# Chain layer of a graph network: the first term of the sum made by ScalarE from f's bank instead of by GpSimd from f's two parts

**Profiler page.** One profiled execution on the slowest core, in us unless ns is written; L12 is line 12 of the kernel. 1 busy time (PEld: TensorE's weight loads), 2 busy tenths in 40 slices (PEclk: granted clock), 3 DMA queues, 4 the chain that ended last, 5 costly groups with the idle time before them and its releaser, 6 DMA issues.

```text
span 318.3 us, 5768 instructions; the slowest of 8 cores (315.5 to 318.3 us)
## 1 busy us (share of the span) xinstructions
PE 293.1 (92%) x2116; PEld 274.9 (86%) x2116; DVE 215.7 (68%) x473; ACT 168.2 (53%) x359; POOL 123.4 (39%) x214
## 2 busy tenths in 40 slices
PE   2699898979989899999999999999999999989990
PEld 1588797868979899999999999989998998878990
DVE  0679289768997775368764437684797569964463
ACT  2679759787666342124532202497269873643332
POOL 0243627226648500015840001435133423866633
PEclk9999999999999999999999999999999999999996
DMA  7999999981000000000000000000000000000032
GB/s 154 279 349 321 307 309 332 309 275 63 2 1 2 0 2 0 2 0 2 1 2 0 2 0 2 0 2 2 2 0 3 0 0 3 0 0 2 16 151 100
DMA packets 6845, 23.85 MB, mean 75 GB/s; under 512 B 672, under 2 KB 1056, under 8 KB 6560
## 3 DMA queue, kind: packets, MB, share of 16 engines
q1 hardware_dynamic: 4608, 15.08, 15.4%
q0 software_dynamic: 2208, 8.39, 8.6%
HBM read 21.37 MB, written 2.10 MB: 74 GB/s over the span
## 4 chain that ended last, share of the span: by engine, by line
PE 56%; DVE 17%; DMA 12%; issue 5%; POOL 4%; ACT 3%; SPq 1%; DVEq 0%; POOLq 0%; ACTq 0%
PE product_ps L561 33%; DMA stage_adj<-in_adj_rows 8%; PE x_ps L494 6%; PE product_ps L611 6%; DMA adj<-in_adj_t 4%; DVE y L1083 2%; PE product_ps L494 2%; DVE mixed L1050 2%; DVE y L1079 2%; PE logit_ps L508 2%; PE product_ps L508 2%; PE turn_ps L451 2%; DVE xt_lo L971 2%; PE x_ps L631 1%; DVE stats L1097 1%
## 5 line engine op out<-in xcount | busy, mean ns | idle before, releaser
L561 PE MATMUL product_ps<-f_hi,adj 128*128 128x256 f32 x640 | 158.0, 287 | 3.0 <-DVE side L1029 1.1
L561 PE MATMUL product_ps<-f_lo,adj 128*128 128x256 f32 x640 | 155.1, 283 | 0.0
L561 PEld LDWEIGHTS product_ps<-f_hi,adj 128*128 128x128 f32 x640 | 122.6, 192 | 4.9 <-DVE side L1029 1.5
L561 PEld LDWEIGHTS product_ps<-f_lo,adj 128*128 128x128 f32 x640 | 122.8, 192 | 0.0
L1231 POOL TENSOR_SCALAR rstd<-mean_var 128x2 f32<-128x2 f32 x32 | 8.6, 268 | 129.8 <-DVE mean_var L1102 129.0
L785 ACT ACTIVATE x<-y,shift,rstd 128x256 f32<-128x256 f32 x63 | 34.4, 593 | 43.9 <-POOL shift L1237 43.9
L685 ACT ACTIVATE xt_hi<-turn_ps 128x512 fp32r<-128x512 f32 x24 | 14.0, 594 | 42.6 <-PE turn_ps L451 42.6
L1015 DVE SCALAR_TENSOR_TENSOR f_lo<-product_ps,norms,f_hi 128x256 fp32r<-128x256 f32 x40 | 19.2, 480 | 25.4 <-ACT f_hi L873 25.1
L873 ACT ACTIVATE f_hi<-product_ps,norms 128x256 fp32r<-128x256 f32 x32 | 14.5, 471 | 34.9 <-PE product_ps L561 34.9
L1029 DVE SCALAR_TENSOR_TENSOR side<-product_ps,norms,side 128x256 f32<-128x256 f32 x48 | 22.6, 475 | 9.7 <-PE product_ps L561 9.7
L494 PE MATMUL x_ps<-w_hi,xt_hi 128*128 128x512 f32 (+1 forms) x64 | 24.5, 383 | 4.0 <-DVE w_lo L1108 3.8
(11 more groups left out here) (126 smaller groups left out, 598.4 us busy)
## 6 DMA issues: line engine op xcount, KB each, us to landing
stage_adj<-in_adj_rows SPq DMA_DIRECT2D x16, 512.0 KB, 11.2
adj<-in_adj_t POOLq DMA_DIRECT2D x8, 512.0 KB, 10.0
adj<-in_adj_t POOLq DMA_DIRECT2D x2, 2048.0 KB, 18.3
x<-in_x SPq DMA_DIRECT2D x4, 512.0 KB, 7.6
stage_adj<-in_weights SPq DMA_DIRECT2D x1, 1024.0 KB, 6.4
out<-x SPq DMA_DIRECT2D x1, 1024.0 KB, 3.9
out<-x SPq DMA_DIRECT2D x3, 256.0 KB, 2.9
gate<-in_weights SPq DMA_DIRECT2D x1, 512.0 KB, 7.7
```

Of the source, the lines that this page charges most:

```text
L561: last = nc.tensor.matmul(product_bank(step, stage, t), block, f, start=(m == 0 and part is f_hi), stop=(m == T - 1 and part is f_lo))
```

**Starting point.**

| what | value |
|---|---|
| median of 3 runs (lowest to highest) | 320.96 us (320.57 to 321.19) |
| the profiled execution's own time | 320.19 us |
| its span on the slowest core (cores: 315.5 to 318.3) | 318.3 us |
| busy: PE, PEld, DVE | 293.1, 274.9, 215.7 us |
| busy: ACT, POOL | 168.2, 123.4 us |
| place 2, first products with its weight | from 90.24 us of the span |

**Reference program.**

```python
def _L1_gnn_ref(h, adj, W, conv_w, conv_b):
    h_trans = jnp.einsum('bni,oi->bno', h, W)
    row_sum = adj.sum(axis=2, keepdims=True) + EPS
    adj_norm = adj / row_sum
    curr = h_trans
    out = conv_w[0] * curr
    for k in range(1, K):                      # K = 4
        curr = jnp.einsum('bnm,bmo->bno', adj_norm, curr)
        out = out + conv_w[k] * curr
    out = out + conv_b[0]
    return jnp.where(out >= 0, out, LEAKY_SLOPE * out)

x = _layernorm(x + _L0_gnn_ref(x, adj, ...))
x = _layernorm(x + _L1_gnn_ref(x, adj, L1_gnn_W, L1_gnn_conv_w, L1_gnn_conv_b))
x = _layernorm(x + _L2_gnn_ref(x, adj, ...))
x = _layernorm(x + _L3_gnn_ref(x, adj, ...))
```

**Patch.** In place 2 alone, ScalarE writes `side[:, t, :]` from the PSUM bank of f, as tap 0 times the bank plus the bias, right ahead of the copy to `f_hi` of the same tile. GpSimd leaves its two operations per pair out there; place 3 is as before. The signal that the first term is there, `pool_side`, is renamed `side_made` and is raised by ScalarE after every second tile in place 2.

```diff
+FIRST_TERM_BY_SCALAR = 2
...
-        pool_side = signal("pool_side", {CHAIN: PAIRS, LAST: PAIRS})
+        side_made = signal("side_made", {CHAIN: PAIRS, LAST: PAIRS})
...
                         nc.scalar.activation(side[:, t, :], x_bank(step, t)[:, D:2 * D], ACT.Copy)
+                    if step.place == FIRST_TERM_BY_SCALAR:
+                        if t == 0:
+                            act.wait_ge(load_small, 16)
+                        if t % 2 == 0:
+                            side_free(step, t)
+                        done = nc.scalar.activation(side[:, t, :], x_bank(step, t)[:, 0:D], ACT.Identity,
+                                                    scale=taps[:, 0:1], bias=taps[:, TAPS:TAPS + 1])
+                        if t % 2 == 1:
+                            done.then_inc(side_made.sem, 1)
                     high_part(step, t)
...
                 if stage == 0 and t % 2 == 0:
 
-                    dve.wait_ge(pool_side.sem, pool_side.at(step, t // 2 + 1))
+                    dve.wait_ge(side_made.sem, side_made.at(step, t // 2 + 1))
...
                 nc.gpsimd.tensor_tensor(pair(side, u), pair(f_hi[:, b].bitcast(F32), u), pair(f_lo[:, b].bitcast(F32), u),
                                         ALU.add).then_inc(pool_h.sem, 1)
-                pool.wait_ge(pool_h.sem, pool_h.at(step, u + 1))
+                pool.wait_ge(pool_h.sem, u + 1)
                 pool.sem_inc(waits_apart, 1)
                 nc.gpsimd.tensor_scalar(pair(side, u), pair(side, u), taps[:, 0:1], taps[:, TAPS:TAPS + 1], ALU.mult,
-                                        ALU.add).then_inc(pool_side.sem, 1)
+                                        ALU.add).then_inc(side_made.sem, 1)
...
-                    if step.layer == CHAIN:
+                    if step.layer == CHAIN and step.place != FIRST_TERM_BY_SCALAR:
                         first_term(step, u)
```

More of the change, by code:

```diff
@@ L991, in read_out @@
                     if t % 2 == 0:
-                        dve.wait_ge(pool_side.sem, pool_side.at(step, u + 1))
+                        dve.wait_ge(side_made.sem, side_made.at(step, u + 1))
                         y_free(step, u)
@@ L1267, in biased @@
                     last = nc.gpsimd.tensor_tensor(side[:, t, :], xs[step.slot][:, t, :], last_bias[:, :], ALU.add)
-                last.then_inc(pool_side.sem, 1)
+                last.then_inc(side_made.sem, 1)
             nc.gpsimd.memset(identity[:, :], 0.0).then_inc(identity_steps, 1)
```

**Forecast.** TensorE was taken as busy nearly all the time in the first graph's chain layer, with one removable pause: 320.96 - 1.07 is 319.9, with a tenth left for a late release, 320.0 us; range 319.3 to 320.8.

**Effect.** The kernel needs nearly the same time, 0.43% less.

| | before | after |
|---|---|---|
| median of 7 runs (lowest to highest) | 320.57 us (320.31 to 321.49) | 319.3 us (318.66 to 320.02) |
| ratio after / before, 95% interval | | 0.9957 [0.9942, 0.9973] |
| profiled execution, its span | 320.19, 318.3 us | 320.02, 318.1 us |
| busy POOL, ACT | 123.4, 168.2 us | 112.2, 171.3 us |

A forecast was written before the change was run, and what follows sets the result against it.

The forecast's parts named there:

- TensorE's one pause: Near the end of the chain layer's first product in the first graph: 0.96 us pause plus 0.11 slow start, 1.07 us in all.
- held up by 0.98 us: VectorE's residual, second operation: 1.67 us beside GpSimd's additions against 0.69 with GpSimd idle; without them, release at about 107.1.
- A tenth: Allowance for a late bank release, taking the forecast time from 319.9 to 320.0 us.
- ScalarE's eight reads: Bank reads ahead of f's high parts: 0.42 us each, 3.4 in all, expected to hide in ScalarE's idle time.
- what is won is kept: After the pause TensorE runs without a gap until the next graph, so the 1.07 us gain stays.
- the 320.96: Time in us of the kernel before, from which the forecast subtracted 1.07 to get 319.9.

**Why the gain came out larger than forecast.**

The main cause of the gain: GpSimd's addition and scaling read SBUF while VectorE wanted to run the two-input operations of the residual, and VectorE stood until GpSimd was done. With ScalarE making the first term, the four operations (two residuals of two each) take 0.68 to 0.69 us instead of 1.40, 1.15, 0.90 and 1.67, and TensorE loses 1.19 us less in the layer. This is read from a stretch of the traces that starts with the first matmul of the fifth tile of f in this layer and ends in its third product, so that the loads at the start, which differ from run to run, are left out. It took 43.80 us before the change and 42.61 after. When GpSimd's work was put back with its result unused, it took 43.81 us; with memsets of like length in its place, which read nothing, 42.61.

Point by point:

- The forecast said that TensorE's one pause, ahead of the sixth output tile of the first product, ends with the release of a bank by a VectorE held up by 0.98 us, and that it would vanish, worth 1.07 us. This held: with ScalarE making the first term of the last two of the four pairs of tiles alone, the pause vanished, and the stretch was 1.06 us shorter than before (43.80 - 42.74).
- The forecast counted one pause. There were two. The residual of the third pair, slowed by 0.7 and 0.5 us in its two operations, made VectorE's remainder of the fifth tile of f late, and TensorE lost 0.12 us there. This step failed: the forecast put this loss at nothing, though it stood in the trace as a start 0.14 us after its neighbour and a matmul of 0.39 instead of 0.28 us, and I looked for idle time, of which none is named there.
- A tenth was taken off for a release that might come late. It was not needed, and this step failed too: the release comes 1.31 us earlier after the start of the stretch (12.26 us instead of 13.57) and not 0.98, since VectorE also won 0.22 us at the first residual operation (0.90 to 0.68 us) and about 0.1 at the pause before. It ended 0.29 us ahead of the matmul that asks for the bank. So the gain was forecast as 0.96 us; it was 1.19 us in the stretch and 1.20 to the end, within the interval of the timed ratio (0.9 to 1.9 us).
- That ScalarE's eight reads would hide held. They cost 0.44 to 0.47 us each from start to start where 0.42 was estimated; ScalarE's last high part started 4.81 us into the stretch, where the forecast had 4.98. With GpSimd's old work beside these reads the stretch took as long as before the change, to 0.01 us.
- That what is won is kept held: 1.19 us in the layer is 1.20 at the end.
- The time itself, 319.3 us, lies right at the low end of the range (319.3 to 320.8), 0.7 below the 320.0 forecast. About 0.24 of this is the gain's two mis-sized terms. Another 0.39, the larger part, is the level: the 320.96 it was subtracted from was the median of three runs, and that of seven was 320.57. The runs after spread from 318.66 to 320.02, and in one execution the cores reached the fifth tile of f at 91.9 to 95.4 us, set by the loads at the start. A range of 0.7 us below the forecast was too narrow for that.

Left open: how much of the harm GpSimd's addition and its scaling each do alone; each ended 0.54 to 0.55 us ahead of a VectorE operation that it had held up, but they were not put back one by one. Open too: with GpSimd's work put back unused, the span ended 0.7 us later than before the change, all of it behind the last computing instruction, in the landing of the last store.

**What to carry to other kernels.**

When an operation of VectorE takes twice its usual time, subtract the end of the GpSimd operation beside it from its own end: the same rest at several places (here 0.54 to 0.55 us) says that it waited and did not run slowly. Moving an elementwise read of SBUF from GpSimd to an engine that has the data in a PSUM bank and idle time can then pay although nobody waits for GpSimd's result: TensorE got back 1.19 us here. How much it pays is decided by what VectorE does next on TensorE's path. When pauses are summed, look for starts that stand further apart than their neighbours, and not for brackets of idle time alone.

**What was unexpected of the hardware.**

Where GpSimd read SBUF beside VectorE's operations with two SBUF inputs, the two took turns by whole operations: an addition of 128x512 took 1.73 us instead of 1.29 behind a residual operation, and the residual operations 1.67 instead of 0.69 behind an addition. Memsets on GpSimd (0.95 us for 128x1024) left the residual operations at 0.68 and 0.69 us, and an addition on GpSimd left VectorE's one-input statistics at 0.43 us.
